# Attention in unrolled steps of two score tiles

### What is the reference?

```python
# x: [2, 256, 256]; ctx: [2, 512, 64]; H, K, D_C, D_CQ, R = 16, 128, 64, 192, 64
hidden = layernorm(x)
q_big = einsum('bshk,hkq->bshq', (hidden @ Wq.T).reshape(b, s, H, K), w_kc_q)
kv = ctx * cos + rotate_half(ctx) * sin
q_r = einsum('bshq,hqr->bhsr', q_big, W_qr)
k_r = einsum('bld,hdr->bhlr', kv, W_kr)
attn = softmax(einsum('bhsr,bhlr->bhsl', q_r, k_r))
ctx_c = einsum('bhsl,bld->bhsd', attn, kv)
out = einsum('bhsd,hkd->bshk', ctx_c, w_kc_kv).reshape(b, s, H * K) @ Wo.T
x = x + tanh(g_xattn) * out
x = x + tanh(g_ffn) * moe(layernorm(x))   # top-8 routing, silu(gate) * up, down, and a shared expert
```

### What does the change do?

A step now handles a unit: both row halves of one head and batch, 128 x 1024 scores in two banks. One reduction takes the maxima of both tiles, one copy takes both transposed tiles, and there is one reciprocal; the exponentials and the products with the reciprocal (on VectorE, as before) stay one for each tile. The transposes have one buffer of two banks, the scores two. `attend` runs as one block of sixteen matmuls. Folds r, f and a have three slots and run two pairs ahead; fold b runs a pair behind, and it, the queries and the folds from the fourth pair on share bank 7. Fold f is one matmul on a block-diagonal weight, laid out on the host. The loop over pairs is unrolled on all engines, and several buffers are shared with the experts' stage.

```diff
+        twin = [stack.enter_context(nc.psum_tensor(f"twin{i}", [P, 2 * L], F32)) for i in range(4)]
+        bank = [twin[i // 2][:, i % 2 * L:(i % 2 + 1) * L] for i in range(8)]
+        CTX_BANK, Q_BANK = 6, 7
...
# ScalarE
+            def exponentials(k):
+                act.wait_ge(s["max_made"], k + 1)
+                if k >= PROBS:
+                    act.wait_ge(s["transposed"], k - PROBS + 1)
+                for sc in range(NS):
+                    i = NS * (k % (TILES // NS)) + sc
+                    nc.scalar.activation(prob[k % PROBS][:, sc, :], score_pair(k)[:, sc, :], ACT.Exp,
+                                         bias=nmax[:, i:i + 1], accum_out=rsum[:, i:i + 1]).then_inc(s["exp_made"], 1)
+            def copy_probT(k):
+                t, b, h = unit_of(k)
+                act.wait_ge(s["transposed"], k + 1)
+                copy(probT[b][h][:, :, :].rearrange("p l n -> p (l n)"), twin[2][:, :], "probT_copied")
+            for k in range(ALL):
+                t, u = k // UNITS, k % UNITS
...
+                if u == 1 and t:
+                    copy_ctx(t - 1, 0)
+                    if t < HP - 1:
+                        copy_B(t - 1)
...
+                if u == 2 and t + 1 < HP:
+                    q_hi(t + 1, 0)
+                    q_hi(t + 1, 1)
+                if u == 3 and t:
+                    copy_ctx(t - 1, 1)
+                exponentials(k)
...
+                if u == 0 and EARLY <= t + 1 < HP:
+                    fold_hi(t + 1)
...
+                if k >= 2:
+                    copy_probT(k - 2)
...
# VectorE
+            def row_max(k):
+                hold("scored", k + 1)
+                v.tensor_reduce(nmax[:, at_unit(k)], score_pair(k), AX, ALU.max, negate=True).then_inc(s["max_made"], 1)
+            for k in range(ALL):
...
+                row_max(k)
...
+                if u == 1 and t:
+                    ctx_split_lo(t - 1, 0)
+                    if t < HP - 1:
+                        B_split_lo(t - 1)
+                    else:
+                        B_split_lo(HP - 2)
+                        B_split_lo(HP - 1)
+                if u == 2 and t + 1 < HP:
+                    q_lo(t + 1, 0)
+                    q_lo(t + 1, 1)
+                if u == 3 and t:
+                    ctx_split_lo(t - 1, 1)
+                if k:
+                    normalise(k - 1)
...
+                if u == 0 and EARLY <= t + 1 < HP:
+                    fold_lo(t + 1)
...
# TensorE
             def queries(t):
                 hold("A_hi_made", t + 1)
                 hold("A_lo_made", t + 1)
+                if t >= 2:
+                    hold("B_lo", t - 1)
...
-                    last = mm(bank[5][:, :], w[:, c, :], y[:, c, :], start=(n == 0), stop=(n == len(parts) - 1))
+                    last = mm(bank[Q_BANK][:, :], w[:, c, :], y[:, c, :], start=(n == 0), stop=(n == len(parts) - 1))
...
+            def scores(k):
+                t, b, h = unit_of(k)
+                if k >= 2:
+                    hold("exp_made", NS * (k - 1))
...
+                for sc in range(NS):
+                    mm(score_pair(k)[:, sc, :], Q[t % 2][h][:, rows_at(b, sc)], K_hi[:, b, :], start=True, stop=False)
+                    last = mm(score_pair(k)[:, sc, :], Q[t % 2][h][:, rows_at(b, sc)], K_lo[:, b, :], start=False,
+                              stop=True)
+                last.then_inc(s["scored"], 1)
+            def transposes(k):
+                if k == 0:
+                    hold("k_lo", B)
+                else:
+                    hold("probT_copied", k)
+                for sc in range(NS):
+                    hold("normalised", NS * k + sc + 1)
+                    for c in range(NL):
+                        at = c * S + sc * P
+                        last = nc.tensor.transpose(twin[2][:, at:at + P], prob[k % PROBS][:, sc, c * P:(c + 1) * P],
+                                                   ident)
+                last.then_inc(s["transposed"], 1)
+            for k in range(ALL):
+                t, u = k // UNITS, k % UNITS
+                scores(k)
...
+                if u == 3 and EARLY <= t + 2 < HP:
+                    fold_f(t + 2)
+                if u == 0 and EARLY <= t + 1 < HP:
+                    fold_a(t + 1)
+                if k >= 2:
+                    transposes(k - 2)
+                if u == 0 and t:
+                    attend(t - 1, 0)
+                    if t < HP - 1:
+                        fold_b(t - 1)
+                    else:
+                        fold_b(HP - 2)
+                        fold_b(HP - 1)
+                if u == 1 and t + 1 < HP:
+                    queries(t + 1)
+                if u == 2 and t:
+                    attend(t - 1, 1)
+                if u == 2 and EARLY <= t + 2 < HP:
+                    fold_r(t + 2)
+                if t == HP - 1 and u == 1:
+                    project(0, range(HP - 2))
+                if t == HP - 1 and u == 3:
+                    project(1, range(HP - 2))
...
```

More of the change, by code:

```diff
@@ L37 @@
 RING = 4
+EARLY = 3
+UNITS = 2 * B
+SLOTS = 3
+PROBS = 3
 CI, CC, CS, CZ = 0, P, P + NL * DC, P + 2 * NL * DC
@@ L91, in gated_cross_attention_moe @@
         rinv = sb("rinv", [P, TILES])
-        prob = [sb(f"prob{i}", [P, L]) for i in range(4)]
+        prob = [sb(f"prob{i}", [P, NS, L]) for i in range(PROBS)]
         probT = [[sb(f"probT{b}{h}", [P, NL, S]) for h in range(2)] for b in range(B)]
@@ L124, in gated_cross_attention_moe @@
         gu = [flat[2 + i][:, TOK:2 * TOK] for i in range(2)]
[L125 to L128, removed]
+        weighted = [prob[i][:, 0, :] for i in range(2)]
+        in_hi, in_lo = Q[0], Q[1]
+        fin = normed
         ident = con[:, CI:CI + P]
@@ L168, in tile_of, with unit_of, fold_bank, score_pair @@
             return i // (2 * NS), i // NS % 2, i % NS
+        def unit_of(k):
+            return k // UNITS, k % UNITS // 2, k % 2
+        def fold_bank(f):
+            return CTX_BANK if f < EARLY else Q_BANK
+        def score_pair(k):
+            return twin[k % 2][:, :].rearrange("p (c l) -> p c l", c=NS)
+        def at_unit(k):
+            return slice(NS * (k % (TILES // NS)), NS * (k % (TILES // NS)) + NS)
+        def B_bank(f):
+            half = 0 if f == HP - 2 else 1
+            return bank[Q_BANK][:, half * DIM:(half + 1) * DIM]
+        def made_by(f):
+            return 16 * (f // SLOTS + 1)
+        ALL = UNITS * HP
+        NQ = 2
         def rows_of(tt):
@@ L195, in _ @@
             sp.dma_start(ctx_sb[:, :, :, :], ctx).then_inc(s["ctx_loaded"], 16)
-            load_b(0)
+            for f in range(1, SLOTS):
+                load_r(f)
+                load_a(f)
             sp.dma_start(gain_raw[:, :], gains).then_inc(s["small_loaded"], 16)
@@ L199, in _ @@
             sp.dma_start(g1[:, :], shared_gate1).then_inc(s["small_loaded"], 16)
+            for f in range(SLOTS):
+                load_b(f)
+            for f in range(SLOTS, HP):
+                load_r(f)
+                load_a(f)
+                load_b(f)
+            sp.wait_ge(s["rT_made"], HP)
             for q in range(RING):
                 sp.dma_start(ffn_raw[q][:, :], dyn(wf_r, q)).then_inc(ffn_loaded[q], 16)
[L203 to L210, removed]
             def load_ffn(slot, q):
@@ L315, in q_hi @@
                 act.wait_ge(s["q_made"], t + 1)
[L316 to L339, removed]
+                copy(Q[t % 2][h][0:DC, :], bank[Q_BANK][DC * h:DC * h + DC, :], "q_hi")
+            def exponentials(k):
[10 more added lines that the diff above has]
+                copy(probT[b][h][:, :, :].rearrange("p l n -> p (l n)"), twin[2][:, :], "probT_copied")
             def copy_ctx(t, b):
                 act.wait_ge(s["attended"], t * B + b + 1)
-                copy(dyn(ctxT_hi[:, :, b * S:(b + 1) * S], t), bank[4][:, 0:S], "ctx_hi")
+                copy(ctxT_hi[:, t, b * S:(b + 1) * S], bank[CTX_BANK][:, 0:S], "ctx_hi")
             def first_weights_hi(q):
@@ L353, in make_pick @@
                                      src.unsqueeze(2).to_broadcast([P, 2, EI]), ACT.Copy).then_inc(s["pick_made"], 1)
[L355 to L388, removed]
+            fold_hi(0)
+            for tt in range(NT):
+                split_nT_hi(tt, tt, "xT1", "xhi1")
+            K_split_hi(0)
+            q_hi(0, 0)
+            q_hi(0, 1)
+            K_split_hi(1)
+            for k in range(ALL):
+                t, u = k // UNITS, k % UNITS
+                if k == 0:
+                    fold_hi(1)
+                if u == 1 and t:
[3 more added lines that the diff above has]
+                    else:
+                        copy_B(HP - 2)
+                        copy_B(HP - 1)
+                if u == 2 and t + 1 < HP:
[4 more added lines that the diff above has]
+                exponentials(k)
+                if k == 3:
+                    fold_hi(2)
+                if u == 0 and EARLY <= t + 1 < HP:
+                    fold_hi(t + 1)
```

(232 more changed lines are left out.)

174 lines of the change are left out of this document (102 added, 72 removed).

### What does the profiler show before the change?

How to read it: one execution, slowest core, us unless ns; L and a number is a source line. 1 busy time by engine, 2 the same in 40 slices (tenths; PEclk the granted TensorE clock), 3 DMA queues, 4 the chain that set the end, 5 groups by cost and what they waited for, 6 DMA issues and landing times.

```text
span 305.1 us, 5749 instructions
## 1 busy us (share of the span) xinstructions
PE 293.4 (96%) x1858; PEld 232.6 (76%) x1858; DVE 235.6 (77%) x485; ACT 157.5 (52%) x337; POOL 68.3 (22%) x48
## 2 busy tenths in 40 slices
PE   3898999999999999999999999999999999999995
PEld 3655767667676667676899888888888888888895
DVE  3588878787887878776667987778777887777876
ACT  2468877777777868788537323332233322333210
POOL 0800000000000000024120244334443344433420
PEclk9999999999999999999999999999999999999999
DMA  7922121212120300003110364455544455554102
GB/s 266 315 82 84 42 83 39 82 39 82 39 82 8 112 0 0 0 0 105 52 54 1 85 208 136 154 152 164 165 143 154 147 164 172 138 160 152 49 1 71
DMA packets 14428, 30.34 MB, mean 99 GB/s; under 512 B 2192, under 2 KB 2960, under 8 KB 14416
## 3 DMA queue, kind: packets, MB, share of 16 engines
q1 hardware_dynamic: 14416, 30.19, 31.9%
HBM read 29.52 MB, written 0.66 MB: 99 GB/s over the span
## 4 chain that ended last, share of the span: by engine, by line
PE 88%; DVE 5%; DMA 2%; ACT 1%; POOL 1%; issue 1%; SPq 1%; DVEq 0%; ACTq 0%; POOLq 0%
PE bank L930 29%; PE bank L981 14%; PE bank L848 10%; PE bank L836 9%; PE bank L828 7%; PE bank L829 4%; PE bank L790 4%; PE bank L866 4%; PE bank L767 2%; DMA ctx_sb<-in_ctx 2%; DVE nmax L549 1%; PE bank L778 1%; PE bank L748 1%; ACT prob L332 1%; DVE in_hi L690 1%
## 5 line engine op out<-in xcount | busy, mean ns | idle before, releaser
L255 POOL TENSOR_TENSOR ffn_lo<-ffn_raw,ffn_hi 128x768 fp32r<-128x768 f32 x33 | 61.3, 1858 | 206.8 <-ACT ffn_hi L290 206.8
L427 ACT ACTIVATE probT<-bank 128x512 f32<-128x512 f32 x32 | 19.1, 596 | 81.1 <-PE bank L930 81.1
L332 ACT ACTIVATE prob<-bank,nmax 128x512 f32<-128x512 f32 x64 | 44.1, 688 | 30.1 <-DVE nmax L549 29.9
L930 PE MATMUL bank<-nT_hi,ffn_hi 128*128 128x512 f32 (+1 forms) x144 | 54.6, 379 | 0.0
L930 PE MATMUL bank<-nT_hi,ffn_lo 128*128 128x512 f32 (+1 forms) x144 | 54.3, 377 | 0.0
L930 PE MATMUL bank<-nT_lo,ffn_hi 128*128 128x512 f32 (+1 forms) x144 | 54.2, 376 | 0.0
L549 DVE TENSOR_REDUCE nmax<-bank 128x1 f32<-128x512 f32 x64 | 44.0, 688 | 12.9 <-PE bank L829 11.1
L685 DVE TENSOR_TENSOR prob<-probT 128x512 f32<-128x512 f32 x29 | 45.4, 1565 | 2.2
L836 PE MATMUL bank<-con,prob 128*128 128x128 f32 x256 | 38.8, 274 | 1.0 <-DVE prob L558 1.0
L836 PEld LDWEIGHTS bank<-con,prob 128*128 128x128 f32 x256 | 31.1, 140 | 10.4 <-issue 1.5
L290 ACT ACTIVATE probT<-bank 128x512 f32<-128x512 f32 x64 | 37.7, 589 | 1.1 <-PE bank L836 1.1
(11 more groups left out here) (116 smaller groups left out, 435.9 us busy)
## 6 DMA issues: line engine op xcount, KB each, us to landing
ffn_raw<-in_w_experts SPq DMA_DIRECT2D x33, 384.0 KB, 3.4
probT<-routed SPq DMA_DIRECT2D x60, 128.0 KB, 2.9
raw_b<-in_w_fold_b SPq DMA_DIRECT2D x8, 320.0 KB, 3.1
raw_r<-in_w_fold_r SPq DMA_DIRECT2D x8, 288.0 KB, 2.9
raw_a<-in_w_fold_a SPq DMA_DIRECT2D x8, 288.0 KB, 2.8
x_sb<-in_x SPq DMA_DIRECT2D x2, 256.0 KB, 3.7
result<-fin SPq DMA_DIRECT2D x4, 128.0 KB, 1.8
con<-in_consts SPq DMA_DIRECT2D x1, 352.0 KB, 4.4
```

Of the source, the lines that this page charges most:

```text
L255: nc.gpsimd.tensor_tensor(ffn_lo[slot][:, :], ffn_raw[slot][:, :], ffn_hi[slot][:, :].bitcast(F32), ALU.subtract).then_inc(s["w_lo"], 1)
L332: nc.scalar.activation(prob[i % 4][:, :], bank[i % 2][:, :], ACT.Exp, bias=nmax[:, i:i + 1], accum_out=rsum[:, i:i + 1]).then_inc(s["exp_m ...
L930: last = mm(dst[:, cols], w, y[:, c, cols], start=(n == 0), stop=(n == 3 * NC - 1))
```

### How long did it take before?

| | before |
|---|---|
| median of 3 runs | 307.69 us (307.38 to 308.44) |
| profiled execution | 307.21 us, span 305.1 us |
| TensorE matmul busy | 293.4 us, 96% |
| VectorE busy | 235.6 us, 77% |
| ScalarE busy | 157.5 us, 52% |
| GpSimd busy | 68.3 us, 22% |
| granted TensorE clock | full speed in every slice |
| 40 to 56 us: TensorE, VectorE, ScalarE busy | 16.00, 12.78, 12.11 us of 16 |
| one `attend` matmul on the page (L848) | 392 ns mean of 256 |

### What was expected?

TensorE was taken to bound the attention stage; a pair became 14.7 + 1.1 + 1.2 = 17.0 us, 0.8 us longer. Seven pairs gave 5.6 us, the last 1.5 us more; forecast 314.5 us, 80% range 305 to 320.

### Did it help?

Run time went up by 4.9%.

The changed kernel takes 323.32 us (median of 6 runs, 322.09 to 327.97) where the kernel before took 307.82 us: a ratio of 1.049, 95% interval 1.0469 to 1.0511. Its profile is of an execution of 327.97 us, with a span of 326.2 us, in which TensorE ran at a lower clock for two short stretches.

What follows compares the result with a forecast made beforehand.

Steps and rivals of the forecast that it cites:

- Slower: Whole kernel: the change makes it slower, chance 0.76, against faster 0.18 and within 0.3% 0.06.
- The two waits of a pair: TensorE in each pair: transposes wait 1.1 us for the copy, second-step queries 1.2 us for the B split.
- The prices behind them: VectorE and ScalarE: maximum over 1024 columns 1.22 us, two exponentials 1.35 us, copy of both tiles 1.0 us.
- TensorE's work in a pair: Attention stage: left to itself, TensorE would need about 14.7 us a pair, against 16.23 us before.
- The 0.8 us that it took off for the attend blocks: TensorE in each pair: four attend blocks become two, which saves some 0.8 us.
- Seven like pairs and 1.5 us for the last: Attention stage: seven pairs each 0.8 us longer, 5.6 us; last pair 1.5 us more, its projections awaiting two B splits.
- The experts' stage: The experts' part of the kernel: it stays as it is.
- The other side: Attention stage: misplaced work covers the waits, TensorE keeps 14.7 us, seven pairs save 10 us, 297.5 us; faster 0.18.

### Why was the prediction right in its direction and wrong in its size?

**The main cause, shown.** The change takes work from TensorE and makes it wait for more than it saves. With four reorderings of instructions on ScalarE, VectorE and, at the start, TensorE, and everything else of the change kept, the kernel took 302.5 us instead of 322 to 323: some 20 us of the changed kernel are waits and what follows from them. Without them the change saved 5.4 us against the 307.9 us of before; with them it lost some 15. In a steady pair TensorE's own work went from 16.23 to 14.98 us, and the waits brought it to 17.61. The waits come from instructions that stand too late in a queue: the split of fold B behind a maximum of 1.22 us on VectorE, the copy of the transposed unit behind two exponentials on ScalarE, and, once these are mended, the copy of the folded A's high part behind two exponentials too. These queues ran in the order of the program in the timelines read here, as with the rows of the copy and the splits above; the Trainium skill says so of the chip ("PSUM — Partial Sum Buffer", Engine vs sequencer instructions: the queues of ScalarE, VectorE and GpSimd are strict FIFO), and the traces agree.

**Slower: right; 314.5 us, with 305 to 320 as the range: too low.** The prediction gave 0.76 to slower, and its reason held: a step became one serial round through the other engines, and TensorE waits for its results. Its terms add up to a loss of 7.1 us (5.6 + 1.5 on 307.7, so 314.8 and not 314.5); the kernel lost some 15.

**The two waits of a pair: right in place, nearly in size.** It said 1.1 us for the transposes on the copy and 1.2 us for the queries on the split of B. The matmul rows show 0.82 to 0.85 and 1.31. Counted on the weight loads, the gaps are 0.98 and 1.52 us, 2.50 together, and that is nearly all of 17.61 - 14.98 = 2.63 us. The prices behind them held too: 1.22 us for the wide maximum was 1223 ns, 1.0 us for the wide copy 1024 ns.

**TensorE's work in a pair: slightly too low.** It said 14.7 us; 14.98 was measured once no wait was left. The 0.8 us that it took off for the attend blocks doesn't come out of its own numbers: eight matmuls 0.10 us apart account for 0.8 of a block's 1.01 us, so two blocks fewer save twice 0.2, some 0.4 us. Measured, a block of sixteen took 1.77 us where two of eight took 2.02, so 0.5 us a pair. A pair of the changed kernel was put at 17.0 us and took 17.6: the loss of a pair was 1.4 us and not 0.8.

**Seven like pairs and 1.5 us for the last: the step that failed.** The sum took seven pairs at 0.8 us and gave the last one 1.5 us, but the pairs at the two ends have less of their own work to cover the same serial round. In a steady pair fold A stands between the first unit's scores and the transposes that wait for the copy. In the second pair no fold stands there, and TensorE waits 2.24 us; the pair lost 3.6 us in the profiled execution, some 1.7 of them by the lower clock that followed the wait. In the last pair the same wait is 1.86 us, the first projection waits 1.53 us for the splits of B, and the last projection but one waits 1.47 us for the last split of the context: 4.9 us in place of the 1.5 that it gave.

**The start, left out.** The sum had no term for it, and the first scores came 4.1 us later. TensorE's queue had the second pair's folds ahead of the first queries, and fold f waited 1.6 us there for a copy that stands behind the split of the keys on VectorE. Only part of it counted: in a kernel with two of the reorderings already made, putting these folds behind the first queries brought the first scores 2.6 us forward, and the kernel gained 1.5 us (312.2 to 310.7).

**The experts' stage: right.** It took 148.7 us in both profiles.

**The other side.** The prediction named 297.5 us for the case that the waits are covered. The kernel as it was changed never came near; with the four orders mended and the steady waits all covered, it was 302.5 us: TensorE's work in a pair was 14.98 us and not 14.7, and waits at the two ends remained in part (0.90 and 1.03 us in the first two pairs, 1.5 us at the last projections).

The waits interact, which the single steps of such a sum don't show. The copy put ahead of the exponentials, alone, gave nothing (324.5 us): 9.2 us of waits for the copy were exchanged for 8.0 us of waits for A's low part and 1.4 us for the products. The splits put ahead of the maximum, alone, gave some 7 us (to 315.6). Both gave some 10 us (to 312.2), and moving the copy of A as well, after the reordered start, another 8.2 us (310.7 to 302.5). Each edit was judged by its whole kernel; how much belongs to each wait alone is not settled by these sums.

### What carries over to other kernels?

When two small steps become one wide step, the bottleneck engine may gain a little, but the first half's result comes only with the second's (a maximum after 1.22 us here and not after 0.69), and everything behind it in the same queue waits as long. So go through each engine's queue and ask, for every result that the bottleneck engine waits for next, which long instruction stands ahead of it although it doesn't need it; and do this for the first and last rounds as well, where less work covers the wait. A moved instruction that gives nothing is not yet evidence against the idea: look at which wait took its place.

### What did the runs show of the hardware?

The two waits of a pair cost more than their matmul rows say: 1.31 and 0.85 us of TensorE's idle time stood for gaps of 1.52 and 0.98 us between weight loads, and a pair shrank by 2.63 us when both were gone.

One attend block of sixteen matmuls took 1.77 us to the next matmul (56.72 to 58.49 in the trace of the changed kernel), two of eight took 2 x 1.01 us (30.41 to 31.42 in the trace of before). A block of eight between matmuls of 128 x 128 had a gap between weight loads of 0.17 us ahead of it and 0.38 us behind it, where matmuls of 128 x 64 and of 128 x 128 meet. The Trainium skill ("TensorEngine Tiling (Array Packing)", Key Properties) says that a change of tiling mode drains TensorE; the gaps agree with it.

Taking the maximum of 1024 columns at once in place of twice 512 saves 153 ns (1376 to 1223 ns). The Trainium skill ("VectorE: DVE Perf Modes", The TRN2 errata) puts an instruction that reads PSUM at 120 cycles and the columns, at 0.96 GHz: by that an estimate of 1.19 us for 1024 columns and 0.66 for 512. The rows show 1.22 and 0.69 us, a little more.

TensorE's clock fell in the profiled execution of the changed kernel right after its two longest waits in the attention, 2.24 and 1.86 us: the granted clock is 1.00 up to 37.4 us, 0.56 from 37.4 to 40.6, near the lower of the two levels (1.2 of 2.4 GHz), and the attend block there took 3.36 us instead of 1.95.

```profile
36.00:37.40 1.40, 1.00 (x8) 0.86 (x8) 1.36 (x3) 0.69 (x2) 0.00 (x0) 1.00 0.00 0
37.40:40.60 3.20, 3.20 (x19) 1.84 (x20) 0.62 (x2) 2.02 (x5) 0.00 (x0) 0.56 0.00 0
...
144.30:147.50 3.20, 3.20 (x19) 1.84 (x20) 0.00 (x0) 1.92 (x4) 1.21 (x1) 0.57 0.00 0
```

With the splits put first, a wait of 2.23 us in the same place was followed by an attend block of 1.95 us at a granted clock of 1.00. So such a wait does not always bring the clock down, and what decides it stays open here.

At the start matmuls also ran at about half their later pace, and for a length that differs between executions: in the profile of the changed kernel score matmuls of 128 x 512 start 0.43 us apart up to 22.4 us and 0.23 us apart from 24.4 us, while the granted clock reads 1.00 throughout. In the kernel with the splits put first, whose TensorE program is the same, the first scores already start 0.23 us apart; from the first unit's scores to the second's it took 1.87 us against 3.41. So up to 1.5 us of a difference between two profiles can lie there, and no run here shows what sets it.
